# A perceiver block on one core: constants in one transfer, the raw expert weights without a ring, their low parts made on VectorE

## The diff under test

The identity and x become one array, and all other constants (13 small transfers before) become one array `consts`, moved by one transfer. The ring `w12` is gone: the raw pieces go to places of the context, `w_raw`, eight in `ctx_c` and three in `ctx_r`, each with a semaphore of its own; piece loads wait only for the second tile's cross products. The broadcasts of the routing weights use the same places, so they now wait until all low parts are made. The low parts are made by VectorE instead of GpSimd. The 13 small transfers of before, nine of them issued by ScalarE's queue, are dropped, and constants are views of `consts_sb`. The orders of all engines are replanned (below, the middle of VectorE's and the sync engine's), and fourteen of the 44 weighings change their engine, seven each way between VectorE and GpSimd.

```diff
     "vector": """
...
-        token_rows:0 sums_inverse:1 value_scale:1 values_t:1 tokens_lo:0 attn_residual:1 stats_2:1 stats_1:2
-        mean_2:1 mean_1:2 top_two:0 top_difference:0 top_index:0 token_rows:1 qkv:2 qk_sum:2 tokens_lo:1
-        stats_1:3 mean_1:3 expert_up:0 top_two:1 expert:0 top_index:1 top_difference:1 expert_up:1 expert:1
-        head_scale:2 expert_up:2 heads_t:2 expert:2 qkv:3 key_blocks:2 qk_sum:3 expert_up:3 expert:3 expert_up:4
-        score_max:2 expert:4 score_centre:2 expert_up:5 expert:5 expert_up:6 expert:6 expert_up:7 expert:7
...
+        sums_inverse:1 token_rows:0 value_scale:1 split:0 values_t:1 split:1 split:2 tokens_lo:0 split:3
+        stats_1:2 attn_residual:1 mean_1:2 stats_2:1 split:4 mean_2:1 token_rows:1 top_two:0 split:5 qkv:2
+        top_difference:0 top_index:0 split:6 qk_sum:2 tokens_lo:1 split:7 split:8 stats_1:3 split:9 mean_1:3
+        expert_up:0 split:10 top_two:1 expert:0 top_difference:1 top_index:1 expert_up:1 expert:1 head_scale:2
+        expert_up:2 heads_t:2 qkv:3 key_blocks:2 qk_sum:3 expert:2 expert_up:3 expert:3 score_max:2 expert_up:4
+        score_centre:2 expert:4 expert_up:5 expert:5 expert_up:6 head_scale:3 expert:6 heads_t:3 expert_up:7
...
     "sync": """
-        x_first:0 x_rest:0 ctx_cols:0 ctx_rows:0 ctx_cols:1 ctx_rows:1 project_in:0 ffn_small:0 ctx_cols:2
-        ctx_cols:3 ctx_rows:2 ctx_rows:3 w12:0 w12:1 w12:2 w12:3 w12:4 w12:5 w12:6 w12:7 w12:8 w12:9 w12:10 w3:0
-        weights_copy:0 weights_copy:1 store:0 store:1""",
+        x_first:0 ctx_cols:0 x_rest:0 consts:0 ctx_rows:0 ctx_cols:1 ctx_rows:1 ctx_cols:2 ctx_cols:3 ctx_rows:2
+        ctx_rows:3 w12:0 w12:1 w12:2 w12:3 w12:4 w12:5 w12:6 w12:7 w12:8 w12:9 w12:10 w3:0 weights_copy:0
+        weights_copy:1 store:0 store:1""",
 }
 
-WEIGHED_BY_VECTOR = frozenset({0, 2, 3, 4, 5, 6, 10, 12, 14, 15, 17, 18, 19, 20, 21, 22, 23, 24, 25, 26, 27, 28, 29, 30, 32, 33, 34, 36, 37, 38, 39, 40, 41, 42, 43})
-W_RING = 4
+WEIGHED_BY_VECTOR = frozenset({1, 2, 5, 8, 9, 11, 12, 13, 15, 16, 17, 18, 19, 20, 21, 22, 23, 24, 26, 27, 28, 29, 30, 31, 32, 33, 34, 36, 37, 38, 39, 40, 41, 42, 43})
...
+        ident_x_sb = sb("ident_x_sb", [P, 1 + NT, D])
+        ident_sb, x_sb = ident_x_sb[:, 0, :], ident_x_sb[:, 1:1 + NT, :]
+        consts_sb = sb("consts_sb", [P, consts.shape[1]])
+        field, at = {}, 0
+        for name, width in fields.items():
+            field[name] = consts_sb[:, at:at + width]
+            at += width
...
+        def w_raw(n):
+
+            rows = ctx_c[:, n, :] if n < 2 * BT else ctx_r[:, 4 * BT - 1 - n, :, :].rearrange("p c d -> p (c d)")
+            return rows.rearrange("p (k f) -> p k f", k=2)
+
+        assert PIECES <= 4 * BT and 2 * SPLIT * P == S
...
-        w12_in = [sem(f"w12_in{n}") for n in range(W_RING)]
+        w12_in = [sem(f"w12_in{n}") for n in range(PIECES)]
...
+        def pieces_split(engine):
+            return sum(stage == "split" for stage, _ in plan(engine))
+
+        def wait_split(engine, n):
+            by = "vector" if ("split", n) in plan("vector") else "gpsimd"
+            pieces = [m for stage, m in plan(by) if stage == "split"]
+            engine.wait_ge(s["w_lo_by_" + by], pieces.index(n) + 1)
...
-            x_t = x.rearrange("(q p) d -> p q d", p=P)
             out_v = out.rearrange("(h t p) d -> h p t d", t=TPH, p=P)
             for stage, n in plan("sync"):
                 if stage == "x_first":
-                    sp.dma_start(x_sb[:, 0:1, :], x_t[:, 0:1, :]).then_inc(s["x_first_in"], 16)
+                    sp.dma_start(ident_x_sb[:, 0:2, :], ident_x[:, 0:2, :]).then_inc(s["x_first_in"], 16)
                 elif stage == "x_rest":
-                    sp.dma_start(x_sb[:, 1:NT, :], x_t[:, 1:NT, :]).then_inc(s["x_rest_in"], 16)
+                    sp.dma_start(ident_x_sb[:, 2:1 + NT, :], ident_x[:, 2:1 + NT, :]).then_inc(s["x_rest_in"], 16)
                 elif stage == "ctx_cols":
                     sp.dma_start(ctx_c[:, batches(n), :], ctx_cols[:, batches(n), :]).then_inc(ctx_c_in[n], 16)
                 elif stage == "ctx_rows":
                     sp.dma_start(ctx_r[:, batches(n), :, :], ctx_rows[:, batches(n), :, :]).then_inc(ctx_r_in[n], 16)
-                elif stage == "project_in":
-                    sp.dma_start(wo_sb[:], wo).then_inc(s["wo_in"], 16)
-                    sp.dma_start(bo_sb[:], bo.partition_broadcast(P)).then_inc(s["wo_in"], 16)
-                elif stage == "ffn_small":
-                    sp.dma_start(rms_col[:], rms_col_d).then_inc(s["ffn_small_in"], 16)
-                    sp.dma_start(gate_sb[:], gate_w).then_inc(s["ffn_small_in"], 16)
-                    sp.dma_start(ids_sb[:], expert_ids.partition_broadcast(P)).then_inc(s["ffn_small_in"], 16)
+                elif stage == "consts":
+                    sp.dma_start(consts_sb[:], consts).then_inc(s["consts_in"], 16)
                 elif stage == "w12":
-                    if n >= W_RING:
-                        sp.wait_ge(s["w_lo_done"], n - W_RING + 1)
-                    sp.dma_start(w12[:, n % W_RING, :, :],
-                                 w12_d[:, :, n * SPLIT * P:(n + 1) * SPLIT * P]).then_inc(w12_in[n % W_RING], 16)
+                    if n < 2 * BT:
+                        sp.wait_ge(s["h_done"], 2)
+                    else:
+                        sp.wait_ge(s["cross_done"], 2)
+                    sp.dma_start(w_raw(n), w12_d[:, :, n * SPLIT * P:(n + 1) * SPLIT * P]).then_inc(w12_in[n], 16)
                 elif stage == "w3":
                     sp.dma_start(w3_sb[:], w3).then_inc(s["w3_in"], 16)
                 elif stage == "weights_copy":
                     sp.wait_ge(s["wT_done"], TPH * (n + 1))
                     sp.dma_start(w_dram[n], wT[:, TPH * n:TPH * (n + 1), :].rearrange("e t p -> e (t p)")).then_inc(s["w_stored"], 16)
                     sp.wait_ge(s["w_stored"], 16 * (n + 1))
-                    sp.wait_ge(s["h_done"], 2)
+                    sp.wait_ge(s["w_lo_by_vector"], pieces_split("vector"))
+                    sp.wait_ge(s["w_lo_by_gpsimd"], pieces_split("gpsimd"))
                     sp.dma_start(w_bcast[:, :, half(n)], w_dram[n].partition_broadcast(P)).then_inc(w_bcast_in[n], 16)
-                    sp.wait_ge(s["cross_done"], 2)
                     sp.dma_start(w_mixed[0:MAIN, :, half(n)],
                                  w_dram[n, 0:MIXED, :].partition_broadcast(MAIN)).then_inc(w_mixed_in[n], 16)
                     for e in range(MIXED, E):
...
-                        pe.wait_ge(s["w_lo_done"], c // SPLIT + 1)
+                        wait_split(pe, c // SPLIT)
...
-                    act.wait_ge(w12_in[q % W_RING], 16 * (q // W_RING + 1))
-                    act.activation(w12_hi[:, :, cols], w12[:, q % W_RING, :, :], ACT.Copy).then_inc(s["w_hi_done"], 1)
+                    act.wait_ge(w12_in[q], 16)
+                    act.activation(w12_hi[:, :, cols], w_raw(q), ACT.Copy).then_inc(s["w_hi_done"], 1)
...
-                elif stage == "split":
-                    cols = slice(q * SPLIT * P, (q + 1) * SPLIT * P)
-                    pool.wait_ge(s["w_hi_done"], q + 1)
-                    pool.tensor_tensor(w12_lo[:, :, cols], w12[:, q % W_RING, :, :], w12_hi[:, :, cols].bitcast(F32),
-                                       ALU.subtract).then_inc(s["w_lo_done"], 1)
...
+                elif stage == "split":
+                    cols = slice(q * SPLIT * P, (q + 1) * SPLIT * P)
+                    dve.wait_ge(s["w_hi_done"], q + 1)
+                    dve.tensor_tensor(w12_lo[:, :, cols], w_raw(q), w12_hi[:, :, cols].bitcast(F32),
+                                      ALU.subtract).then_inc(s["w_lo_by_vector"], 1)
...
+        "ident_x": np.concatenate([np.eye(P, dtype=f32)[:, None, :], x.reshape(-1, P, D).transpose(1, 0, 2)], axis=1),
+        "consts": np.concatenate(list(fields.values()), axis=1),
```

More of the change, by code:

```diff
@@ L22 @@
     "tensor": """
[L23 to L31, removed]
+        x0_t:0 cross_scores:0 centre:0 x0_t:1 gelu_t:0 x0_t:2 x0_t:3 cross_out:0 x1_t:0 bias:0 cross_scores:1
+        qkv:0 gelu_t:1 cross_out:1 x1_t:1 bias:1 qkv:1 scores:0 cross_scores:2 probs_t:0 scores:1 values:0
+        probs_t:1 project:0 values:1 gelu_t:2 cross_scores:3 tokens_t:0 cross_out:2 gelu_t:3 project:1 bias:2
+        route:0 x1_t:2 qkv:2 tokens_t:1 cross_out:3 expert:0 x1_t:3 expert:1 route:1 expert:2 qkv:3 expert:3
+        expert:4 scores:2 expert:5 weights_t:0 expert:6 weights_t:1 bias:3 expert:7 probs_t:2 expert:8 expert:9
+        scores:3 expert:10 values:2 expert:11 expert:12 probs_t:3 expert:13 project:2 down:0 expert:14 values:3
+        expert:15 down:1 expert:16 project:3 tokens_t:2 down:2 down:3 down:4 route:2 expert:17 down:5 expert:18
+        tokens_t:3 down:6 expert:19 down:7 expert:20 route:3 expert:21 weights_t:2 down:8 expert:22 down:9
+        expert:23 weights_t:3 down:10 expert:24 down:11 expert:25 down:12 expert:26 down:13 expert:27 down:14
```

(127 more changed lines are left out.)

64 lines of the change are left out of this document (20 added, 44 removed).

## What the kernel has to compute

```python
# 1. cross attention without softmax, per batch element
h = einsum('eth,efh->etf', layernorm(x), ctx);  x = x + einsum('etf,efh->eth', gelu(h), ctx)
# 2. self attention: 16 query heads of 8, 4 key/value heads, rms-normed q and k, distance bias, causal
q = rmsnorm(y @ wq + bq, qn_w); k = rmsnorm(...kv..., kn_w)      # y = layernorm(x)
x = x + softmax(q k^T / sqrt(8) + bias) v @ wo + bo
# 3. experts: 8 of width 352, the two best of each token weighed
y = rmsnorm(layernorm(x), rms_w);  logits = y @ gate_w.T
w_full = softmax(top 2 of logits), 0 elsewhere
x = x + sum_e w_full[e] * ((silu(y @ W1[e].T) * (y @ W2[e].T)) @ W3[e].T)
```

## Where the time went without the edit

| what | value |
|---|---|
| median of 3 runs | 125.51 us (124.92 to 125.99) |
| profiled execution | 125.99 us, span 124.2 us |
| busy: PE / DVE / ACT / POOL | 91.9 / 67.6 / 48.5 / 55.1 us |
| PE busy from 93.5 to 121 us | 27.02 of 27.50 us, granted clock 1.00 |
| GpSimd's low parts (L683) | 11 x 1,289 ns = 14.2 us |
| constants land, the last of them | the mask setup on VectorE (L720) had waited 9.8 us for `bias_sb` |
| second store of routing weights | issued at 94.11 us, its broadcast at 95.43 us |
| 70 to 80 us | PE busy 6.78 us, granted clock 0.66 |

### Profiler output for the unedited kernel

How to read it: one execution, slowest core, us unless ns; L and a number is a source line. 1 busy time by engine, 2 the same in 40 slices (tenths; PEclk the granted TensorE clock), 3 DMA queues, 4 the chain that set the end, 5 groups by cost and what they waited for, 6 DMA issues and landing times. The chain is left out here.

```text
span 124.2 us, 2084 instructions
## 1 busy us (share of the span) xinstructions
PE 91.9 (74%) x670; PEld 72.0 (58%) x670; DVE 67.6 (54%) x193; ACT 48.5 (39%) x119; POOL 55.1 (44%) x106
## 2 busy tenths in 40 slices
PE   0068778746499759679591058999988999999981
PEld 0013525323376349558470025998878999999860
DVE  0430013596331567887960069977653666665941
ACT  4013166243957956337240034246433334233010
POOL 1450013410795569999960067589993000001200
PEclk9999999999756999999999756999999999999999
DMA  3999999995035311002192990000000991000101
GB/s 103 314 373 353 402 326 428 425 388 195 0 84 169 90 45 45 0 3 84 33 436 101 332 241 6 0 0 5 0 0 3 284 279 36 0 0 0 42 0 42
DMA packets 11146, 17.59 MB, mean 142 GB/s; under 512 B 1649, under 2 KB 9985, under 8 KB 9985
## 3 DMA queue, kind: packets, MB, share of 16 engines
q1 hardware_dynamic: 9840, 17.07, 40.4%
q10 hardware_dynamic: 1296, 0.41, 1.4%
HBM read 17.19 MB, written 0.28 MB: 141 GB/s over the span
## 5 line engine op out<-in xcount | busy, mean ns | idle before, releaser
L835 DVE TENSOR_TENSOR ffn_h<-ctx_c 128x256 f32<-128x256 f32 x24 | 12.9, 540 | 15.5 <-DMA ctx_c<-w_dram 8.1
L483 PE MATMUL ps_D<-ffn_h,w_sb 128*128 128x256 f32 x44 | 14.6, 416 | 7.1 <-DVE ffn_h L835 7.1
L692 POOL TENSOR_TENSOR ffn_h<-ctx_c 128x256 f32<-128x256 f32 x8 | 6.1, 766 | 28.1 <-PE ps_A L483 19.7
L683 POOL TENSOR_TENSOR w_lo<-w,w_hi 128x512 fp32r<-128x512 f32 x11 | 14.2, 1289 | 6.6 <-ACT w_hi L579 6.5
L483 PEld LDWEIGHTS ps_D<-ffn_h,w_sb 128*128 128x128 f32 x44 | 7.4, 210 | 7.3 <-DVE ffn_h L835 7.3
L472 PE MATMUL ps_C<-yT_hi,w_hi 128*128 128x256 f32 x28 | 10.1, 361 | 1.8 <-DVE ctx_c L823 1.8
L472 PE MATMUL ps_A<-yT_hi,w_hi 128*128 128x256 f32 x30 | 11.1, 371 | 0.0
L483 PE MATMUL ps_A<-ffn_h,w_sb 128*128 128x256 f32 x44 | 11.1, 378 | 0.0
L472 PE MATMUL ps_B<-yT_hi,w_hi 128*128 128x256 f32 x30 | 10.5, 351 | 0.0
L473 PE MATMUL ps_A<-yT_lo,w_hi 128*128 128x256 f32 x30 | 8.4, 281 | 0.0
L473 PE MATMUL ps_B<-yT_lo,w_hi 128*128 128x256 f32 x30 | 8.4, 280 | 0.0
(11 more groups left out here) (126 smaller groups left out, 237.9 us busy)
## 6 DMA issues: line engine op xcount, KB each, us to landing
ctx_c<-in_ctx_cols SPq DMA_DIRECT2D x4, 1024.0 KB, 13.0
ctx_r<-in_ctx_rows SPq DMA_DIRECT2D x4, 1024.0 KB, 15.2
w<-in_w SPq DMA_DIRECT2D x11, 256.0 KB, 3.2
ctx_c<-w_dram SPq DMA_DIRECT2D x2, 1024.0 KB, 5.3
w_sb<-in_w SPq DMA_DIRECT2D x1, 1408.0 KB, 6.0
ctx_r<-w_dram SPq DMA_DIRECT2D x2, 576.0 KB, 7.3
ctx_r<-w_dram SPq DMA_DIRECT2D x4, 96.0 KB, 7.1
out<-resid SPq DMA_DIRECT2D x2, 128.0 KB, 1.8
```

Of the source, the lines that this page charges most:

```text
L483: pe.matmul(o[:, 0:HALF], w3_sb[:, c, :], ffn_h[:, i % H_RING, :], start=(c == 0), stop=(c == CHUNKS - 1)).then_inc(s["down_done"], 1)
L683: pool.tensor_tensor(w12_lo[:, :, cols], w12[:, q % W_RING, :, :], w12_hi[:, :, cols].bitcast(F32), ALU.subtract).then_inc(s["w_lo_done"], 1)
L692: pool.tensor_tensor(ffn_h[:, i % H_RING, :], ffn_v[:, i % V_RING, :], weights_of(c, h), ALU.mult).then_inc(s["weighed_by_gpsimd"], 1)
L835: dve.tensor_tensor(ffn_h[:, i % H_RING, :], ffn_v[:, i % V_RING, :], weights_of(c, h), ALU.mult).then_inc(s["weighed_by_vector"], 1)
```

## Timing with the edit

New time over old: 0.908, so faster.

| | before | after |
|---|---|---|
| median, same chips | 125.93 us (124.92 to 128.30, 12 runs) | 116.39 us (113.66 to 118.29, 12 runs) |
| ratio | 1 | 0.908, 95% interval 0.901 to 0.915 |
| profiled execution | 125.99 us, span 124.2 us | 118.29 us, span 116.5 us |
| VectorE / GpSimd busy | 67.6 / 55.1 us | 70.2 / 44.0 us |
| mean granted clock | 0.945 | 0.941 |

The executions of the changed kernel scatter by 4%; the ratio is of the fastest executions of each kernel (of the changed one two of twelve, 113.66 and 114.62 us), and by it the time is 125.5 x 0.908 = 114.0 us, where the medians of all would give 0.924. The profile after is of the slowest of the twelve, 118.29 us, so its times are late ones.

The account below looks back on a forecast made before the run. The prediction took the routing weights' arrival to bound the kernel's middle: 125.5 less 7.1 (wait), 1.5 (slow clock) and 0.5 (constants), plus 1.5 (splits on VectorE), is 117.9 us; predicted 118.0 us, range 114.5 to 122.0 us.

Parts of the forecast that it names:

- Main cause: At the first down product: with the sync queue free early, TensorE's whole 7.1 us wait for the routing weights should go.
- Slow clock: TensorE after that idle time: granted clock 0.60 for six microseconds; 1.2 to 2.4 us regained, 1.5 us counted.
- the sum: Whole kernel: 125.5 - 7.1 - 1.5 - 0.5 + 1.5 = 117.9 us.
- How the queue is freed: Sync queue: without the ring, all raw pieces and down weights follow the context transfers, long before the routing weights are ready.
- Routing weights at about 56 us, and the broadcast down at 63.5 us: First half's routing weights: stored at about 56 us, broadcast there at about 63.5 us, 9 us earlier than before.
- Splits on VectorE cost 1.5 us on the path: VectorE, stretch with the first two tiles' attention: eleven subtractions of about 0.68 us, 7.5 us, 1.5 us on the path.
- Constants worth 0.5 us: First tiles: constants by about 10 us instead of 18 us gain only 0.5 us, as the context transfers bind there.
- The way to the other side, 127.5 us: VectorE's splits delay the routing weights by 7.5 us, broadcast no earlier, slow clock kept: about 127.5 us; slower by over 1%: 0.04.
- GpSimd's relief of 14.2 us: GpSimd loses eleven splits of 1.29 us that delayed the routing chain and expert products 8 to 11; no term given.

## Review

### Why the prediction was wrong

The prediction named the right main cause and forecast 118.0 us (range 114.5 to 122.0 us); the ratio of 0.908 gives 114.0 us, just below the range. What failed is its price for everything beside the freed queue: 0.5 us for the early constants and no term at all for the new orders, where the two together brought about 3 us. The steps one by one:

- **Main cause, right.** Before, the sync queue was bound to the raw weights until 60.5 us, because a ring place came free only when GpSimd had made a low part, and the routing weights of the first half, ready at 55.8 us, then went behind the down weights. TensorE stood for 7.1 us at the first down product. With nothing changed but the place of the last three raw pieces, so that the queue was free at 42.8 us, the kernel went from 126.2 to 118.0 us (ratio 0.932, that is 8.5 us of 126): most of the 11.6 us that the whole change brings (ratio 0.908). The prediction had 7.1 us for the wait and 1.5 us for the slow clock behind it, together 8.6 us.
- **Slow clock, right in this stretch, too large in the sum.** TensorE's granted clock was 0.50 (1.2 of 2.4 GHz) from 70.0 to 76.8 us, from within the idle time of 7.1 us to 4 us behind it. In the kernel with the freed queue this stretch isn't there. Between the profiles of the two, the first down product comes 7.1 us earlier and the output's stores 7.8 us earlier, so only 0.7 us lie behind the product, where the sum had 1.5 us. And the changed kernel isn't rid of slow stretches: in its profile (118.29 us) the granted clock is 0.50 from 32.2 to 39.1 us, much as before (32.4 to 39.3 us, and not 37 to 43 us, where the text ahead of the change puts this stretch), and again from 52.7 to 59.5 us, and its mean is 0.941 against 0.945 before.
- **How the queue is freed, incomplete.** The prediction credited the missing ring. Moving only the low parts to VectorE, with the ring kept, frees the queue at 52.2 us and gives the same ratio, 0.932; and the changed kernel with a ring of four put back has 0.907, as without. Either part is enough to free the queue, and the two don't add.
- **Routing weights at about 56 us, and the broadcast down at 63.5 us.** In the profiled execution after, of 118.29 us, the weights were stored only at 60.1 us and the broadcast was down at 66.9 us, when GpSimd's first weighing had waited for it, against 72.3 us before; in the kernel with the ring put back, profiled at 112.99 us, it was 54.8 and 61.5 us. The order of size was right, and TensorE waited for them in neither.
- **Splits on VectorE cost 1.5 us on the path, not seen in the time.** The price of one was right (0.69 us for 0.68). Put into the old order, what is left for them is a delay of about 1.0 us at the tokens of the second tile and 1.6 us at the routing weights (2.8 and 3.4 us in the profile, of which 1.9 us stood there before the first split), and yet the time was that of the kernel with the queue freed alone. In the new orders, with the early constants, the tokens came at 45.2 us in the profile after (118.29 us) and at 42.1 us in that of the kernel with the ring put back (112.99 us), against 45.6 us before; what the splits cost there was not measured apart. The wait of the broadcast for all low parts cost nothing: the last of them was made at 48.6 us, far ahead of the store at 60.1 us.
- **Constants worth 0.5 us, because the context binds the start, and the new orders worth nothing: this is the step that failed.** Beyond the freed queue the change gained 0.932 less 0.908, that is 3 us, where the prediction, with its 0.5 us of gain and 1.5 us of cost, had a loss of 1 us. These 4 us are the distance from 118.0 to 114.0 us. (The 3 us are the less certain number: the medians of all executions make it 1.4 us for the changed kernel, and 3.5 us for the kernel with the ring put back.) The context did not bind as said: the key blocks of the second tile, 27.1 us before, came at 26.0 us in the profile after and at 24.5 us in that of the kernel with the ring put back, 1.1 to 2.6 us earlier. The gain comes from the early constants and the new orders together. With the constants in separate transfers again, under the new orders, the kernel took 125.0 us (ratio 1.004): VectorE stood 12.0 us before the mask setup, with the norms of three tiles behind it. With the single transfer under the old orders the kernel with the freed queue got no faster but about 1% slower (0.945 against 0.932), since the rest of x came later and the norm of the first tile stood behind it. Treating the constants as a term of their own, priced from the waits before, could not find this.
- **The way to the other side, 127.5 us, did not come, and its figure doesn't follow from its own rows.** Had the splits pushed the routing weights back by their full 7.5 us, to 63.3 us, then with the 1.3 us from store to broadcast and the 5.4 us of the broadcast these would have been down at 70.0 us, still ahead of the 72.3 us before.

The share of the new orders alone was not measured apart from the low parts on VectorE and the exchanged weighings, and neither was GpSimd's relief of 14.2 us, which the prediction named and gave no term. What makes the executions of the changed kernel scatter between 113.7 and 118.3 us also stays open: the profile of one of 118.29 us and that of the kernel with the ring put back, of 112.99 us, differ from about 12 us on (a group of 32 products takes 1.94 us in one and 1.06 us in the other), by 1.5 us at the key blocks of the second tile and by 5.3 us at the store of the routing weights (60.1 against 54.8 us), and that is the whole difference at the end.

Two places of the Trainium skill bear on this. "GPSIMD Engine Reference", section "Engine selection", sends elementwise work on a tile to VectorE, as GpSimd is about twice as slow with two inputs; the trace agrees (1,289 ns for a low part on GpSimd, 688 ns on VectorE). "DMA: Bandwidth & Descriptors", section "Rules for kernel authors", advises to coalesce many small transfers into a large one. Here the last constants did arrive 10 us earlier in one transfer, issued at 2.1 us ahead of most of the context (mask setup at 8.2 instead of 18.2 us), but it paid only with orders that use it: under the old ones the kernel was about 1% slower.

### What to carry to other kernels

Look at what a transfer queue that issues in order is waiting for, and what is stuck behind that: a ring freed by a slow engine can hold up a small transfer on which the whole next stage hangs, and here either of two ways of draining the ring earlier recovered the time (ratio 0.932 with each), so that two of them must not be added up. When a change brings data earlier and also reorders the engines, price the two as one: an operation placed early for data that is early becomes a wait in front of everything behind it when the data isn't.

### What the runs showed of the hardware that was not expected

A store of 8 KB took 5.74 us until the transfer that waited for it could be issued when it went out 0.6 us behind the 1.4 MB of the down weights, and 1.33 us with nothing in flight. In the profile after, the granted clock was 0.50 from 52.7 to 59.5 us; TensorE was idle from 51.1 to 54.8 us there. In the changed kernel with a ring of four places put back (112.99 us) there were again two stretches at 0.50, but of 3.4 us each (from 31.5 and from 41.7 us) instead of 6.8 us. Without any change of the code, the same kernel's mean granted clock lay between 0.941 and 0.956, with times from 113.7 to 118.3 us: 0.956 went with 117.1 us and 0.954 with 113.7 us.
